# Storing attention's output turned and unscaled, and scaling it in the closing stage

## The chip, the cores and the metric

The kernel runs on one core of one Trainium2 chip. The metric is the device time of one execution in microseconds (us), as the median of several executions. Besides those there is one profiled execution, from which every row below comes.

## The reference

Two layers of a small model on x of shape (4, 1024, 256). The first layer is attention (16 heads of width 16) gated by a mixture of eight experts; the second is a linear recurrence gated by a feed-forward part. What matters here:

```
xn = layernorm(x)
q, k, v = xn Wq, xn Wk, xn Wv                  # 16 heads of width 16
a = softmax(causal(q k^T / 4));  o = a v       # per head
s = o Wout
g = silu(moe(xn));   x = x + s * g             # 8 experts, top 2, capacity 1280
xn = layernorm(x)
s = recurrence(xn W_in + b_in) C + xn D
g = silu(ffn(xn));   x = x + s * g
```

Softmax divides by the sum of its weights. The kernel takes that sum as a 17th column of v that is all ones, so the product with v gives 16 unscaled outputs and one sum per head and token.

## The kernel before

There are four blocks, one after the other, with every engine meeting between them: `build_project`, `build_attend`, `build_experts`, `build_finish`. Each engine has its own instruction list, written out by hand in order, and waits on semaphores. Nothing is reordered at run time, so an instruction that waits holds up all behind it on its engine. Issues of transfers by SyncE (SP) and indirect transfers by GpSimd (POOL) are part of those lists.

**Attention** works on 16 units (4 batch rows by 4 quads of heads). A unit has 12 slots (`NS`): 4 for the first 512 queries (half 0), 8 for the second (half 1). In a slot TensorE makes four score matrices (L918), which ScalarE exponentiates (L964) and GpSimd masks, and the products with v of two slots earlier (L899, into `outps`); beside them it makes four tiles of scores of a later unit (L873), from which VectorE takes the row maxima (L989, L993; the splitting of the maxima, L1005 to L1020, follows in slots 7 and 8). When a half is complete, ScalarE copies `outps` into `outT` (L958, in slot 6 for half 0 and slot 2 of the next unit for half 1). `outT` holds 17 rows per head by 512 tokens. One slot later, in `turn_out`, TensorE turns it with four transposes into `small` (L887); another slot later, in `normalise`, VectorE takes the reciprocal of the sums (L1026) and multiplies (L1029), and SyncE stores the rows (L791). `turn_max` (L879) shares the bank `small`. SyncE also loads the next units' operands (13 transfers in slot 2) and the turned maxima (slot 9, L775).

**Experts.** For each of eight experts TensorE makes gate and up products, then the down product in five row tiles (`down`). Between them it turns the next expert's queue tiles (`turn_queue`, L1224): tile t may be turned only when VectorE has split tile t-2 (`qlo`, L1345). VectorE then also splits the next weights (L1340).

**Closing stage** (`first` of `build_finish`). For eight chunks of 512 tokens: SyncE loads the attention rows (L1524), TensorE turns them (`turn_attn`, L1604), ScalarE rounds them into `ahi` (`attn_hi`, L1696), VectorE makes the rest `alo` (`attn_lo`, L1780), TensorE multiplies by Wout (`project`, 24 products) and ScalarE keeps the result (L1700). GpSimd gathers the experts' answers of the first two chunks (`gather`, a copy L1564 and eight indirect transfers L1569), then runs `front(0)`: a power (L1575) for the layernorm and a multiply (L1578). VectorE's list has, among its `attn_lo`, the mixing of the answers (`mix`), `add_first(0)` after the one of chunk 4, the variance after chunk 5's, and after chunk 6's `root(0)` and `scale_rows(0)`, which wait for GpSimd's power; chunk 7's follows them. When all eight projections are kept, TensorE turns the first normalised chunk (`turn_xn`, L1626), and eight steps of the recurrence and the feed-forward part follow.

## Time and profile before

| | |
|---|---|
| median of 3 runs | 1394.89 us (1394.78 to 1396.25) |
| time of the profiled execution | 1390.35 us |
| its span, first to last instruction | 1388.6 us |
| TensorE busy over the span | 1249.5 us (90%) |
| VectorE | 1006.1 us (72%) |
| ScalarE | 701.1 us (50%) |
| GpSimd | 338.7 us (24%) |
| mean granted TensorE clock | 0.956 of full speed |

Busy shares are averages over four stages with different limits; attention runs from about 217 to 692 us, the experts to 1072 us, the closing stage's preparation from 1073 to 1120 us. What a change in a stage is worth must be read from that stage.

### The profile page before, as it was taken

What the parts mean: (1) busy time and instruction counts of PE and PEld (TensorE: products, weight loads), DVE (VectorE), ACT (ScalarE), POOL (GpSimd) and SP (SyncE); (2) the same over time, 40 slices, a digit from 0 to 9 for tenths busy, and PEclk for the clock granted to TensorE, in tenths of its full rate; (3) what the DMA queues carried; (4) which work ended last, traced back from release to release, by engine and by line L of the source; (5) the groups of instructions that cost most, each with busy time, mean ns of one, the idle gap of its engine ahead of it and who ended that gap; (6) DMA issues with size and microseconds to landing.
All of it is one profiled execution on the core that took longest, in us unless ns stands there. A gap on an engine that the chain in (4) does not pass through costs nothing. (4 is left out here: it accounts for less than half of the span.)

```text
span 1388.6 us, 23173 instructions
## 1 busy us (share of the span) xinstructions
PE 1249.5 (90%) x8203; PEld 885.3 (64%) x8203; DVE 1006.1 (72%) x2607; ACT 701.1 (50%) x1462; POOL 338.7 (24%) x378
## 2 busy tenths in 40 slices
PE   6777547999999999999789999999978789999997
PEld 6666412333333333333289999999967778888887
DVE  7799967999999999988045564555633478888873
ACT  3355302777777777787644454455523433333332
POOL 1066471112111122277400000000030444444110
PEclk9999855999999999999989999999989899999999
DMA  8067798354566446621133123331220712222100
GB/s 299 2 154 177 162 157 166 51 79 63 75 85 87 67 63 84 84 66 52 56 141 129 50 92 118 130 129 39 103 99 32 219 31 62 69 69 70 37 16 31
DMA packets 119443, 128.28 MB, mean 92 GB/s; under 512 B 45140, under 2 KB 96022, under 8 KB 119328
## 3 DMA queue, kind: packets, MB, share of 16 engines
q1 hardware_dynamic: 112704, 112.37, 35.6%
q0 software_dynamic: 6144, 13.65, 3.6%
q10 hardware_dynamic: 480, 0.79, 0.4%
q8 instruction: 65, 1.06, 0.3%
q14 instruction: 50, 0.41, 0.1%
HBM read 85.08 MB, written 44.43 MB: 93 GB/s over the span
## 5 line engine op out<-in xcount | busy, mean ns | idle before, releaser
L964 ACT ACTIVATE probs<-scoreT 128x512 f32<-128x512 f32 (+3 forms) x768 | 329.1, 496 | 127.4 <-PE scoreT L918 122.0
L873 PE MATMUL score<-kst,qst 96*128 96x512 bf16 (+3 forms) x768 | 253.1, 345 | 28.8 <-DMA vst<-v_rows 22.7
L989 DVE CUSTOM_DVE_ANT_0 score<-score,queue 128x512 f32<-128x512 f32 (+3 forms) x512 | 245.4, 506 | 42.1 <-PE score L873 36.4
L918 PE MATMUL scoreT<-qst,kst 99*128 99x512 bf16 (+3 forms) x768 | 240.6, 333 | 10.1 <-issue 6.0
L918 PEld LDWEIGHTS scoreT<-qst,kst 99*128 99x128 bf16 x768 | 74.7, 99 | 189.8 <-ACT probs L964 135.1
L993 DVE TENSOR_REDUCE rowmax<-score 128x1 f32<-128x512 f32 x256 | 175.6, 686 | 6.8 <-PE score L873 6.7
L899 PE MATMUL outps<-probs,vst 128*17 128x512 f32 (+3 forms) x1536 | 161.9, 493 | 2.4 <-POOL probs L839 1.7
L839 POOL TENSOR_SCALAR_AFFINE_SELECT probs<-probs 128x512 f32<-128x512 f32 x128 | 81.9, 640 | 330.7 <-ACT probs L964 330.6
L873 PEld LDWEIGHTS score<-kst,qst 96*128 96x128 bf16 x768 | 76.1, 99 | 92.0 <-DMA vst<-v_rows 23.1
L1300 ACT CAST hhi<-hidden 128x320 fp32r<-128x320 f32 x128 | 59.0, 461 | 125.4 <-DVE hidden L1355 125.4
L1359 DVE TENSOR_TENSOR hlo<-hidden,hhi 128x320 fp32r<-128x320 f32 x128 | 65.1, 509 | 77.8 <-ACT hhi L1300 77.8
L1355 DVE TENSOR_TENSOR hidden<-act_out,ups 128x320 f32<-128x320 f32 x128 | 62.3, 487 | 62.7 <-ACT act_out L1296 40.3
L1206 POOL TENSOR_SCALAR fresh<-fresh 128x1536 f32<-128x1536 int32 x2 | 8.2, 4096 | 327.6 <-DMA fresh<-in_L_attn_Wout 327.6
L1725 ACT CAST fhhi<-fhidden 128x512 fp32r<-128x512 f32 x48 | 29.8, 621 | 86.3 <-DVE fhidden L1857 86.3
L989 DVE DVE_READ_ACCUMULATOR2_ANT rowmax<- 128x1 f32 x512 | 72.7, 142 | 0.0
L107 PE MATMUL yps<-split,fhhi 128*128 128x256 f32 x224 | 65.0, 290 | 6.8 <-DVE fhlo L1780 4.6
L1569 POOL DMA_INDIRECT answer<-answers,index x64 | 63.4, 991 | 23.5 <-issue 17.1
L819 POOL DMA_INDIRECT queues<-xn_all,slots x64 | 63.1, 986 | 15.5 <-issue 14.1
L899 PEld LDWEIGHTS outps<-probs,vst 128*17 128x17 f32 x1536 | 25.8, 95 | 62.8 <-ACT probs L964 45.8
L108 PE MATMUL yps<-split,fhlo 128*128 128x256 f32 x224 | 64.3, 287 | 0.0
L109 PE MATMUL yps<-split,fhhi 128*128 128x256 f32 x224 | 64.2, 287 | 0.0
L1296 ACT ACTIVATE act_out<-gps 128x320 f32<-128x320 f32 x128 | 55.5, 433 | 5.4 <-PE gps L109 5.4
(287 smaller groups left out, 3226.8 us busy)
## 6 DMA issues: line engine op xcount, KB each, us to landing
qk_parts<-parts SPq DMA_DIRECT2D x32, 384.0 KB, 2.7
qst<-qk_parts SPq DMA_DIRECT2D x96, 128.0 KB, 7.4
kst<-qk_parts SPq DMA_DIRECT2D x90, 128.0 KB, 7.9
fresh<-in_L_ffn_wg SPq DMA_DIRECT2D x8, 1024.0 KB, 7.1
fresh<-in_L_ffn_wu SPq DMA_DIRECT2D x8, 1024.0 KB, 9.1
raw<-in_L_ffn_wd SPq DMA_DIRECT2D x8, 1024.0 KB, 11.3
queues<-zeros SPq DMA_DIRECT2D x10, 512.0 KB, 7.1
queue<-queues SPq DMA_DIRECT2D x8, 640.0 KB, 5.1
```

Of the source, the lines that this page charges most:

```text
L107: nc.tensor.matmul(out, left[0], right[0], start=first, stop=False)
L108: nc.tensor.matmul(out, left[1], right[0], start=False, stop=False)
L109: return nc.tensor.matmul(out, left[0], right[1], start=False, stop=last)
L839: nc.gpsimd.affine_select(out=tile, in_=tile, compare_op=ALU.is_ge, fill=0.0, base=0, pattern=[[0, 4], [1, P]], channel_multiplier=-1).the ...
L873: nc.tensor.matmul(bank[:, 0:width], qst[q][0:STACK, h, qt * P:(qt + 1) * P], kst[q][0:STACK, h, k0:k0 + width], start=True, stop=True).th ...
L899: mm = nc.tensor.matmul(outps[32 * h:32 * h + VW, off:BANK], vst[q][:, j, h * VW:(h + 1) * VW], probs[s % 3][:, h, off:BANK], start=j == 0 ...
L918: nc.tensor.matmul(scoreT[m % NTURNED][:, off:BANK], kst[q][:, h, j * P:(j + 1) * P], qst[q][:, h, qc * BANK + off:(qc + 1) * BANK], start ...
L964: nc.scalar.activation(probs[s % 3][:, h, off:BANK], scoreT[m % NTURNED][:, off:BANK], ACT.Exp).then_inc(exp_done, 1)
L989: nc.vector.tensor_tensor_reduce(out=bank, in0=bank, in1=causal[:, BANK - width:BANK], scale=1.0, scalar=-3e38, op0=ALU.add, op1=ALU.max, ...
L993: nc.vector.tensor_reduce(top, bank, AX.X, ALU.max).then_inc(max_done, 1)
L1359: nc.vector.tensor_tensor(hlo[:, f, cols], hidden[n % 2][:, :], hhi[:, f, cols].bitcast(F32), ALU.subtract).then_inc(hlo_done, 1)
L1569: nc.gpsimd.indirect_dma_start(answer[k][s][:, t, :], None, g.answers, bass.IndirectOffsetOnAxis(ap=index[s][:, k, t:t + 1], axis=0)).then ...
```

## The change

In attention, `turn_out` and `normalise` are gone, with their buffers. SyncE stores `outT` as it is: for each half eight transfers, for each of four heads one of 16 rows by 512 tokens into `attn_t` (head channel by token) and one of the row of sums into `weight_sums`. ScalarE's copy into `outT` now also waits for the stores of the unit before. `turn_max` waits for `max_copied` and no more for `normalise`.

In the experts' block the sums (16 by 4096 values, laid out as 128 by 512) are loaded once; after the first expert's gate and up products VectorE takes one reciprocal of all of them; SyncE stores the result into `shares`, ahead of the first expert's rows.

In the closing stage each chunk loads the turned output, and the reciprocals in two transfers that repeat each head's row on 16 partitions. GpSimd multiplies the two (`scale_attn`, 128 by 1024 values, once for each of eight chunks, between and behind its gathers and ahead of `front(0)`). `turn_attn` is gone; ScalarE and VectorE read the scaled output from SBUF instead of PSUM. The loads of chunk n wait for `alo_done` of chunk n-2 instead of its turning. `TAIL`, the number of slots that run on past a unit, falls from 5 to 4, which moves GpSimd's late sends and the splitting of the first expert's weights one slot earlier in the last batch row.

```diff
-TURN_OUT = {TPC + LAG + 1: 0, LAG + 1: 1}
-NORMALISE = {TPC + LAG + 2: 0, LAG + 2: 1}
+KEEP_OUT = {TPC + LAG + 1: 0, LAG + 1: 1}
-TAIL = LAG + 3
+TAIL = LAG + 2
...
-        small = psum("small", [P, TPC, P])
-        smallb = small[:, 0, :].bitcast(BF16)
+        small = psum("small", [P, P])
+        smallb = small[:, :].bitcast(BF16)
...
+        KEPT = 16 * 2 * 4
         def slots(eng, slot):
...
-                    if s in NORMALISE:
-                        qc = NORMALISE[s]
+                    if s in KEEP_OUT:
+                        qc = KEEP_OUT[s]
-                            sp.wait_ge(heads_step, PRIME + ((i * QUADS + done) * 2 + qc + 1) * 2)
+                            sp.wait_ge(out_copied, PRIME + (i * QUADS + done) * 2 + qc + 1)
-                            sp.dma_start(g.attn_rows[bass.ds(row * L + qc * BANK, BANK), 4 * DH * q:4 * DH * (q + 1)].rearrange(
-                                "(t p) c -> p t c", p=P), heads[qc][:, :, :]).then_inc(heads_out[qc], 16)
+                            tokens = bass.ds(row * L + qc * BANK, BANK)
+                            for h in range(4):
+                                head = 4 * q + h
+                                sp.dma_start(g.attn_t[head * DH:(head + 1) * DH, tokens],
+                                             outT[qc][32 * h:32 * h + DH, :]).then_inc(out_kept[qc], 16)
+                                sp.dma_start(g.weight_sums[head:head + 1, tokens],
+                                             outT[qc][32 * h + DH:32 * h + VW, :]).then_inc(out_kept[qc], 16)
...
-                    sp.wait_ge(heads_out[qc], PRIME + 16 * B * QUADS)
+                    sp.wait_ge(out_kept[qc], PRIME + KEPT * B * QUADS)
             @block.gpsimd
...
                 def turn_max(u):
-                    pe.wait_ge(heads_step, PRIME + (2 * u - 1) * 2)
+                    pe.wait_ge(max_copied, PRIME + u)
-
-                def turn_out(u, qc):
-                    pe.wait_ge(out_copied, PRIME + 2 * u + qc + 1)
-                    pe.wait_ge(heads_step, PRIME + (2 * u + qc) * 2)
-                    for t in range(TPC):
-                        mm = nc.tensor.transpose(small[:, t, :], outT[qc][:, t * P:(t + 1) * P], g.ident[:, :])
-                    mm.then_inc(out_turned, 1)
                 def values(u, q, s):
...
-                    if s in TURN_OUT and exists(i, unit - TURN_OUT[s]):
-                        if s == LAG + 1:
-                            pe.wait_ge(max_copied, PRIME + u + (1 if exists(i, unit) else 0))
-                        turn_out(u - TURN_OUT[s], TURN_OUT[s])
...
                     if s in COPY_OUT and exists(i, unit - COPY_OUT[s]):
+                        act.wait_ge(out_kept[half], PRIME + KEPT * (u - half))
...
-                def normalise(u, qc):
-                    turned = small[:, :, :].rearrange("p t (h c) -> p (t h) c", h=4)
-                    over = recip[:, :, :].rearrange("p t h -> p (t h)")
-                    dve.wait_ge(out_turned, PRIME + 2 * u + qc + 1)
-                    nc.vector.reciprocal(over, turned[:, :, DH]).then_inc(heads_step, 1)
-                    dve.wait_ge(heads_step, PRIME + (2 * u + qc) * 2 + 1)
-                    dve.wait_ge(heads_out[qc], PRIME + u * 16)
-                    nc.vector.tensor_tensor(heads[qc][:, :, :].rearrange("p t (h c) -> p (t h) c", h=4),
-                                            turned[:, :, 0:DH], over.unsqueeze(2).broadcast_to([P, TPC * 4, DH]),
-                                            ALU.mult).then_inc(heads_step, 1)
-
                 def slot(i, k):
-                    if s in NORMALISE and exists(i, unit - NORMALISE[s]):
-                        normalise(u - NORMALISE[s], NORMALISE[s])
-
...
+        sums = sb("sums", [P, H * N // P])
...
-                    else:
+                    if e == 0:
+                        sp.wait_ge(sums_turned, PRIME + 1)
+                        sp.dma_start(g.shares.rearrange("h (a t) -> (h a) t", a=P // H), sums[:, :]).then_inc(sums_out, 16)
+                    if not more:
...
                 def first():
+                    sp.dma_start(sums[:, :], g.weight_sums.rearrange("h (a t) -> (h a) t", a=P // H)).then_inc(sums_in, 16)
+                sp.wait_ge(sums_out, PRIME + 16)
...
+                    if e == 0:
+                        dve.wait_ge(sums_in, PRIME + 16)
+                        nc.vector.reciprocal(sums[:, :], sums[:, :]).then_inc(sums_turned, 1)
...
-        attn = [state[s][:, :, :].rearrange("p c (a d) -> p (c a) d", d=D) for s in range(2)]
+        attn = state
+        shares = two("shares", [P, KC, CHUNK])
-        attn_ps = [tps, gate_bank]
...
                 def load_attn(n, s):
-                    sp.wait_ge(attn_turned, PRIME + n - 1)
-                    sp.dma_start(attn[s][:, :, :], g.attn_rows[rows_of(n), :].rearrange("(t p) d -> p t d", p=P)).then_inc(attn_in[s], 16)
+                    sp.wait_ge(alo_done, PRIME + n - 1)
+                    sp.dma_start(attn[s][:, :, :], g.attn_t[:, rows_of(n)].rearrange("(c p) t -> p c t", p=P)).then_inc(attn_in[s], 16)
+                    for c in range(KC):
+                        heads = g.shares[c * P // DH:(c + 1) * P // DH, rows_of(n)]
+                        sp.dma_start(shares[s][:, c, :], heads.unsqueeze(1).broadcast_to([P // DH, DH, CHUNK])).then_inc(attn_in[s], 16)
                 def load_x(n, s):
...
+                def scale_attn(n, s, i):
+                    pool.wait_ge(attn_in[s], PRIME + 16 * (1 + KC) * (i + 1))
+                    nc.gpsimd.tensor_tensor(attn[s][:, :, :], attn[s][:, :, :], shares[s][:, :, :], ALU.mult).then_inc(attn_scaled, 1)
+
                 def first():
+                    scale_attn(0, 0, 0)
                     gather(0, 0, 0)
+                    scale_attn(1, 1, 0)
+                    scale_attn(2, 0, 1)
+                    scale_attn(3, 1, 1)
                     gather(1, 1, 0)
+                    for n in range(B, 2 * B):
+                        scale_attn(n, n % 2, n // 2)
                     front(0, 0, 0)
...
             @block.tensor
             def _(pe):
-                def turn_attn(n, s, i):
-                    pe.wait_ge(attn_in[s], PRIME + 16 * (i + 1))
-                    pe.wait_ge(alo_done, PRIME + n - 1)
-                    for t in range(TPC):
-                        for c in range(KC):
-                            mm = nc.tensor.transpose(attn_ps[s][:, c, t * P:(t + 1) * P], attn[s][:, t, c * P:(c + 1) * P], g.ident[:, :])
-                    mm.then_inc(attn_turned, 1)
-
                 def rows_product(out_ps, hi, lo, w, chunks, tiles=range(TPC)):
...
                 def first():
-                    turn_attn(0, 0, 0)
-                    for i in range(0, B - 1):
-                        for s in range(2):
-                            turn_attn(i * 2 + s + 1, 1 - s, turn(s, i))
-                            project(i * 2 + s, s)
-                    turn_attn(2 * B - 1, 1, B - 1)
-                    for s in range(2):
-                        project(2 * B - 2 + s, s)
+                    for n in range(2 * B):
+                        project(n, n % 2)
...
                 def attn_hi(n, s):
-                    act.wait_ge(attn_turned, PRIME + n + 1)
+                    act.wait_ge(attn_scaled, PRIME + n + 1)
-                    nc.scalar.copy(ahi[s], attn_ps[s][:, :, :]).then_inc(ahi_done, 1)
+                    nc.scalar.copy(ahi[s], attn[s][:, :, :]).then_inc(ahi_done, 1)
                 def keep_projection(n, s):
...
                 def attn_lo(n, s):
-                    nc.vector.tensor_tensor(alo[s], attn_ps[s][:, :, :], ahi[s].bitcast(F32), ALU.subtract).then_inc(alo_done, 1)
+                    nc.vector.tensor_tensor(alo[s], attn[s][:, :, :], ahi[s].bitcast(F32), ALU.subtract).then_inc(alo_done, 1)
                 def add_first(n, s, i):
...
-    g.attn_rows = nc.dram_tensor("attn_rows", [N, D], F32, kind="Internal").ap()
+    g.attn_t = nc.dram_tensor("attn_t", [H * DH, N], F32, kind="Internal").ap()
+    g.weight_sums = nc.dram_tensor("weight_sums", [H, N], F32, kind="Internal").ap()
+    g.shares = nc.dram_tensor("shares_t", [H, N], F32, kind="Internal").ap()

```

## Rows read from the trace of the kernel before

**Rows 1.** The stretches view: busy time of each engine, clock, transfers.
```profile
300.00:400.00 100.00, 99.26 (x700) 35.58 (x703) 91.97 (x319) 75.79 (x180) 16.48 (x26) 1.00 0.58 78
...
1085.00:1091.00 6.00, 5.94 (x31) 5.94 (x32) 1.93 (x6) 0.47 (x1) 4.23 (x7) 0.56 0.85 249
...
1076.00:1078.50 2.50, 1.39 (x7) 1.39 (x8) 0.00 (x0) 0.00 (x0) 1.46 (x2) 0.50 1.07 369
```
Columns: from:to and length, busy us (instructions) of PE, PEld, DVE, ACT and POOL, granted clock, share of the transfer engines, GB/s.

**Rows 2.** Who waited for whom, 245 to 600 us.
```profile
DVE score L989 <- PE score L873: 21.0, 51, 0.5
```
Columns: who waited <- for whom: us in total, times, longest.

**Rows 3.** TensorE in order of time, about two calls of `turn_out`.
```profile
307.49 0.60 PE L887 MATMUL small<-ident,outT 128*128 128x128 f32 x4
307.93 0.38 PE L918 MATMUL scoreT<-qst,kst 99*128 99x512 bf16 x1
...
336.00 0.60 PE L887 MATMUL small<-ident,outT 128*128 128x128 f32 x4
```
Columns: start, length in us, engine, line, operation, and in brackets the idle time before.

**Rows 4.** The tile `heads`: duration in ns (minimum, median, maximum).
```profile
L1029 DVE TENSOR_TENSOR heads<-small,recip x32: 423/425/426, 251.4 to 691.9; 128x256 f32<-128x256 f32 x32
```

**Rows 5.** Reciprocals in the grouped view: busy us, mean ns of one.
```profile
L1026 DVE RECIPROCAL recip<-small 128x16 f32<-128x16 f32 x32 | 8.1, 255 | 32.9 <-PE small L887 32.9
...
L558 DVE RECIPROCAL row<-total 128x32 f32<-128x32 f32 x1 | 0.4, 354 | 0.0
```

**Rows 6.** All engines in order of time, the end of attention.
```profile
690.30 0.59 ACT L958 COPY outT<-outps 128x512 f32<-128x512 f32 x1 [1.42 <-PE outps L899]
...
692.40 0.36 SPq L791 DMA_DIRECT2D attn_rows<-heads  x1
```

**Rows 7.** Issue of the turned maxima in ns; landing of the L791 stores.
```profile
L775 SPq DMA_DIRECT2D qst<-maxturned x48: 514/590/626, 217.5 to 660.3; - x48
...
DMA to landing us min/median/max: 1.9/1.9/2.5
```

**Rows 8.** The end of the first expert's gate and up products.
```profile
735.09 0.75 DVE L1345 TENSOR_TENSOR qlo<-tps,qhi 128x256 fp32r<-128x256 f32 x2
...
736.65 0.38 PE L1224 MATMUL tps<-ident,queue 128*128 128x128 f32 x2
```

**Rows 9.** GpSimd in order of time, the first gather and its end.
```profile
1075.70 0.19 POOL L1564 COPY index<-slots 128x8 uint32<-128x8 uint32 x1 [46.12 <-issue]
...
1086.56 0.13 POOL L1589 MEMSET rstd_power<- 128x4 f32 x1
1110.95 1.06 POOL L1575 TENSOR_TENSOR power<-fvar,rstd_power 128x4 f32<-128x4 f32 x1 [13.21 <-DVE fvar L1808]
```

**Rows 10.** GpSimd's multiply of 128 by 1024 values, ns.
```profile
L1578 POOL TENSOR_TENSOR side<-fxn,dmat x8: 2417/2786/2793, 1114.3 to 1333.8; 128x1024 f32<-128x1024 f32 x8
```

**Rows 11.** Loads of attention rows (L1524, 512 KB each), and the first turning.
```profile
DMA to landing us min/median/max: 3.7/4.7/8.9
1077.11 1.97 PE L1604 MATMUL ftps<-ident,state 128*128 128x128 f32 x8 [7.49 <-DMA state<-attn_rows]
```

**Rows 12.** GpSimd and VectorE in order of time, 1143 to 1147 us.
```profile
1143.89 2.79 POOL L1578 TENSOR_TENSOR side<-fxn,dmat 128x1024 f32<-128x1024 f32 x1 [2.30 <-DVE fxn L1827]
...
1143.73 0.68 DVE L1862 TENSOR_TENSOR fhlo<-fhidden,fhhi 128x512 fp32r<-128x512 f32 x1
...
1146.06 1.17 DVE L1862 TENSOR_TENSOR fhlo<-fhidden,fhhi 128x512 fp32r<-128x512 f32 x1
```

**Rows 13.** The steps of a chunk in the closing stage, and the stage's end.
```profile
L1696 ACT CAST fhhi<-ftps x4: 993/1016/1026, 1082.7 to 1106.7; 128x1024 fp32r<-128x1024 f32 x4
L1780 DVE TENSOR_TENSOR fhlo<-ftps,fhhi x4: 1217/1222/1226, 1083.8 to 1110.7; 128x1024 fp32r<-128x1024 f32 x4
1119.59 1.10 PE L1626 MATMUL ftps<-ident,fxn 128*128 128x128 f32 x8 [1.10 <-ACT projected L1700]
```

**Rows 14.** The first projection: its first product, and the copy behind it.
```profile
1085.06 0.58 PE L107 MATMUL yps<-split,fhhi 128*128 128x256 f32 x1 [4.56 <-DVE fhlo L1780]
...
1090.53 1.02 ACT L1700 COPY projected<-yps 128x1024 f32<-128x1024 f32 x1 [5.94 <-PE yps L109]
```

More of the change, by code:

```diff
@@ L705, in build_attend @@
         outT = [sb(f"outT{n}", [P, BANK], F32) for n in range(2)]
-        recip = sb("recip", [P, TPC, 4], F32)
-        heads = [sb(f"heads{n}", [P, TPC, 4 * DH], F32) for n in range(2)]
         score = [psum(f"score{n}", [P, BANK]) for n in range(NSCORE)]
@@ L737, in build_attend @@
         out_copied = sem("out_copied")
[L738 to L740 removed]
+        out_kept = [sem(f"out_kept{n}") for n in range(2)]
         LOADS = 2 * len(TERMS) + 1
         MAXSTEPS = 6
+        KEPT = 16 * 2 * 4
         def slots(eng, slot):
```

8 lines of the change are left out of this document (4 added, 4 removed).

## The prediction

> **What bounds the kernel now.** I read the stretches first, then the waits inside the stage that loses work, then all engines in order of time where the stages meet, and last the stage that gains work, because the page's busy shares mix four stages.
>
> In attention TensorE is busy 99.3 of 100 us and VectorE 92.0, at full clock [rows 1]. VectorE is the one that waits: 21.0 us of 355 for scores [rows 2]. So TensorE's list sets the pace, with VectorE close behind. One unit takes 336.00 - 307.49 = 28.5 us [rows 3]. In the closing stage the engines take turns: chunk by chunk turn, round, subtract, multiply, keep. It ends when TensorE turns the first normalised chunk at 1119.6 us [rows 13]; behind that TensorE is full again, so what this stage gains or loses moves the end.
>
> **Attention.** A call of turn_out holds TensorE from 307.49 to 307.93, so 0.43 to 0.44 us, and the next score product starts right behind it [rows 3]. There are 32 calls. The last is not in the stream but in the tail (below), so 31 x 0.43 = 13.3 us go, if nothing else holds each slot. VectorE loses 0.255 + 0.425 = 0.68 us per half [rows 4, 5], 21.1 us over 31 halves, so it keeps its distance and does not become the bound. Upper end: were VectorE the true pacemaker, its 21 us would be the gain. Lower end: if a wait for scores or exponentials takes back most of each gap, 5 us. I take 13.3, since the products stand back to back on both sides of the call.
>
> What is added is hidden. SyncE issues 8 stores per half instead of 1. At the 0.36 us of the old store to the 0.59 us of the turned maxima [rows 6, 7] this is 2.9 to 4.7 us, twice in a unit of 28.5 us; with 13 loads and three rows of maxima (1.8 us) its list is some 18 us long. Behind the stores of half 0, which can start when the copy of slot 6 is done, stand the turned maxima of slot 9, about three slots of 2.4 us later, or 7 us: they fit. Behind those of half 1 stands nothing until slot 7. ScalarE's new wait asks for stores issued a whole unit earlier, with a landing of 1.9 us [rows 7]: no cost. Without this cover each late store would hold ScalarE's copy, and with it the next products with v, for up to 4 us.
>
> **The tail of attention.** Before, the last copy starts at 690.30 and ends at 690.9; turning and scaling follow, the store is issued at 692.40 and lands 1.9 us later, at 694.3 [rows 6, 7]. After, the eight stores start at 690.95. With 7 intervals of 0.36 to 0.59 us the last is issued at 693.5 to 695.1 and lands at 695.4 to 697.0. SyncE must see it before the block ends. Cost 1.1 to 2.7, taken 1.8 us (intervals of 0.46).
>
> **The reciprocal in the first expert.** From 16 to 32 values per partition a reciprocal goes from 255 to 354 ns, 6.2 ns a value [rows 5]; 512 values take 0.354 + 480 x 0.0062 = 3.3 us. By an elementwise operation's rate the bound below is 0.7 us. It stands ahead of VectorE's split of the next queue tile, which now starts at 735.09 and takes 0.38; TensorE turns the third tile at 736.65 [rows 8]. After, the split ends at about 738.9 and TensorE stands still until 739.0: 2.3 us, none at the lower bound, since there is 1.1 us of slack. The rest of VectorE's list here has more slack than that. The load of the sums is long in, and the store of the reciprocals delays only row stores.
> VectorE: DVE Perf Modes (the Trainium skill, section on the fixed hardware budget) says reciprocal runs as an iterative divide with a repeat count of 8. Eight times the 1.2 ns a value of the subtraction in rows 13 would be 4.9 us, the stall 3.9 and the whole sum +18.4; the rows' own slope is five times, and by it the sum stays +16.8.
>
> **The closing stage.** GpSimd gets eight multiplies of 128 x 1024. Its own multiply of this shape takes 2.42 to 2.79 us [rows 10]; I take 2.6. They stand among two gathers of 1086.56 - 1075.70 = 10.9 us [rows 9]. A load is now three transfers and 1 MB instead of 0.5 MB. Alone, 0.5 MB lands in 3.7 us at best [rows 11]. The other 0.5 MB adds 1.4 us at the 369 GB/s that the stage's transfers reach [rows 1]; so 5.1, taken 5.2 us. Rounding takes 1.0, subtracting 1.2 [rows 13], a hand-over 0.1.
> Step by step: the first multiply starts when the first load is in, 1077.1 [rows 11] plus 1.4 = 1078.4 (the old start was the landing), and ends 1081.0. Gather to 1092.0. Multiplies of chunks 1 and 2 to 1097.2. Chunk 3's load waits for alo of chunk 1.
> Here a wait appears that the old stage did not have. At 1143.89 GpSimd starts a multiply until 1146.68. VectorE's subtraction of two SBUF operands at 1146.06 takes 1.17 instead of 0.68 [rows 12], that is, it ends as if it had started when GpSimd was through. Before, attn_lo read one operand from PSUM; now it reads both from SBUF, beside multiplies. So alo of chunk 1 starts at 1097.2 and not 1095.7 and is done at 1098.5. The load lands at 1103.7, multiply 3 ends 1106.3, the second gather 1117.3, multiplies 4 and 5 at 1122.5. Alo of 4 is held until then and ends 1123.8; load 6 lands 1129.0; add_first takes VectorE 2.5 us, alo of 5 ends 1127.6, load 7 lands 1132.8. Multiply 6 ends 1131.6; multiply 7, disputing the way with alo of 6, ends at about 1136.0. The power takes 1.1 [rows 9], root and scale_rows 2.2, alo of 7 1.3: 1140.6. Its projection takes 5.4 us at the low level of the clock, 1.2 GHz, as the first one did [rows 1, 14] (0.56 mean in that stretch, after TensorE had mostly waited), or 2.8 at 2.4 GHz; keeping it, 1.1. turn_xn starts at 1144.6 to 1147.0 instead of 1119.6: 25 to 27.4 us later, taken 26.
> SBUF — State Buffer (the Trainium skill, section "SBUF: two separate sides") says that a VectorE operation with two SBUF inputs and a GpSimd operation that reads SBUF exclude each other for the whole instruction. The trace agrees, by the 1.17 us. Without the rule the chain comes out 2.5 us shorter, with it as worked out.
> Bounds. Below: GpSimd's own work without any wait for loads, 8 x 2.6 + 21.8 + 1.1 from 1078.4, is 1122.1, then 2.2 + 1.3 + 2.8 + 1.1 gives 1129.5, or 10 us later than before. Above: loads of 6.5 us and a low clock in all of it, 32.
>
> **The sum.** -13.3 + 1.8 + 2.3 + 26 = +16.8 us. The profiled execution took 1390.35 us around its span of 1388.6; it would take 1407.2. The median of the runs is 1394.89, 4.5 above; with the same difference I predict 1411.7 us.
>
> **The rivals.**
> 1. VectorE paces attention. For it: 92 of 100 us busy. Against: it waits for scores. The stage gains 21, the net is +9, time 1404.
> 2. Attention gives almost nothing back: the freed slots fill with waits for exponentials. For it: three score banks couple the engines tightly. Against: products back to back about the call. Gain 5, net +25, time 1420.
> 3. Not slower: the loads are always in ahead of GpSimd, so the closing stage costs only its floor of 10. For it: the gathers cover two of the loads. Against: three chunks' loads wait for an alo two chunks back. Net -13.3 + 4.1 + 10 = +0.8, time 1395.7. The stage must cost under 12 us for the kernel not to be slower, and under 6.4 to be faster.
> 4. GpSimd's spans are rough, and its multiply is in truth as cheap as VectorE's subtraction, 1.2 us. 8 x 1.4 = 11.2 less leaves +5.6, time 1400.5. Against: the held subtraction shows the multiply at work until the end of its span [rows 12].
> 5. Late stores hold the copies in attention: 1 us a half would be +32, time 1440.
>
> **How the numbers follow.** No change that a measurement can tell means within 0.2%, 2.8 us. Chances: forecast 0.56, rival 1 0.12, 2 0.09, 3 0.13, 4 0.05, 5 0.05. Slower: 0.56 + 0.12 + 0.09 + 0.05 + 0.05 = 0.87. Rival 3 stands at +0.8 by its own price, and with attention between its ends of -5 and -21 on either side; I give same 0.06 and faster 0.07 of it. The forecast's own range is 1405 to 1420, by the clock of one projection, 2.5 us of held subtractions, the loads' times and the bounds of tail and reciprocal. The 8 in 10 range reaches to rivals 1, 2 and 4 and leaves out 3 and 5, 0.18: 1398 to 1422.
>
> **What would show it.** Attention's unit at 27.6 us instead of 28.5, with TensorE still full. The last of eight stores at about 694. A reciprocal of 3.3 us at 735 on the old scale, and a gap of 2.3 us ahead of a queue turning. GpSimd full or waiting for loads between 1078 and 1136, multiplies of 2.6 us, and turn_xn some 26 us after its old place relative to the stage's start. Wrong would make it: loads that never end a wait, a subtraction unhindered by the multiplies, a unit shorter than 27.3 or longer than 28.2 us.

## The result, and the profile after

The kernel with the change takes 1414.95 us (median of four runs, 1412.38 to 1416.25); the kernel before, beside it on the same chip, 1394.84 us (four runs, 1394.23 to 1396.25). The ratio is 1.014 (95% interval 1.0122 to 1.0159): slower by 20 us, where I forecast 17. The profiled execution took 1413.78 us around a span of 1412.0, at a mean clock of 0.924 (before 1390.35, 1388.6 and 0.956).

To compare stages I cut both spans at the same events: the first and the last copy into `outT`, the first turning of the queue, SyncE's first load of the closing stage, and `turn_xn` of the first chunk. Where the expectations below have 379.4 and 79.9 us, they rounded the starts first.

| stage, us | before | after | difference | forecast |
|---|---|---|---|---|
| up to the first copy of attention | 245.8 | 246.9 | +1.1 | 0 |
| attention, first to last copy | 444.5 | 430.0 | -14.5 | -13.3 |
| last copy to the first queue turning | 7.4 | 8.1 | +0.7 | +1.8 |
| experts, to the first closing load | 375.5 | 379.5 | +4.0 | +2.3 |
| closing load to `turn_xn` | 46.4 | 79.8 | +33.4 | +26 |
| rest | 269.0 | 267.7 | -1.3 | 0 |
| span | 1388.6 | 1412.0 | +23.4 | +16.8 |

**Attention.** The stretches view (columns as in [rows 1]), and below it ScalarE in order of time, three copies into `outT`:

```profile
300.00:400.00 100.00, 99.24 (x700) 33.75 (x702) 91.80 (x313) 76.75 (x186) 17.77 (x28) 1.00 0.56 79
```

```profile
301.94 0.58 ACT L949 COPY outT<-outps 128x512 f32<-128x512 f32 x1
320.55 0.58 ACT L949 COPY outT<-outps 128x512 f32<-128x512 f32 x1
329.49 0.58 ACT L949 COPY outT<-outps 128x512 f32<-128x512 f32 x1
```

The first and third are one unit apart: 27.55 us, where before it was 28.5 [rows 3]. TensorE is as full as in [rows 1], and VectorE, though it lost two operations a half, is still busy 91.8 us of 100. The stores show nowhere as a wait of any size.

**The tail.** All engines in order of time:

```profile
676.88 0.59 ACT L949 COPY outT<-outps 128x512 f32<-128x512 f32 x1 [1.41 <-PE outps L893]
677.50 0.31 SPq L790 DMA_DIRECT2D attn_t<-outT  x1
...
680.64 0.28 SPq L792 DMA_DIRECT2D weight_sums<-outT  x1
682.30 0.40 SPq L1171 DMA_DIRECT2D raw<-in_L_ffn_wd  x1
...
684.97 1.11 PE L1210 MATMUL tps<-ident,queue 128*128 128x128 f32 x4 [8.14 <-POOLq L1185]
```

The eighth store is issued 3.76 us after the copy began; before, the only store was issued after 2.1 us [rows 6]. SyncE's first issue of the next block (L1171) follows 1.66 us after that last store; before it followed 2.85 us after the only one (695.25 after 692.40).

**The reciprocal.** VectorE and TensorE in order of time, and the stretches view behind it:

```profile
722.40 3.35 DVE L1355 RECIPROCAL sums<-sums 128x512 f32<-128x512 f32 x1
725.66 0.69 DVE L1331 TENSOR_TENSOR qlo<-tps,qhi 128x256 fp32r<-128x256 f32 x2
726.08 0.69 PE L1210 MATMUL tps<-ident,queue 128*128 128x128 f32 x2 [1.97 <-DVE qlo L1331]
```

```profile
727.00:731.00 4.00, 4.00 (x26) 4.00 (x26) 3.88 (x3) 2.05 (x3) 0.00 (x0) 0.69 0.20 67
```

TensorE stands for 1.97 us, and its turning then takes 0.69 us and not the 0.38 of [rows 8], which is the low of its two levels, 1.2 GHz. The mean granted clock is 0.69 in the stretch behind it, with TensorE full, and the next turning comes 4.65 us after this one (730.73). The standing and the low level do not always go together. In the kernel of experiment 3 below TensorE stands as long, at 1.00 before and after (720 to 740 us), and the next turning comes 3.14 us later:

```profile
724.35 0.44 PE L1210 MATMUL tps<-ident,queue 128*128 128x128 f32 x2 [1.96 <-DVE qlo L1331]
...
727.49 0.38 PE L1210 MATMUL tps<-ident,queue 128*128 128x128 f32 x2
```

**The closing stage.** GpSimd in order of time (its transfers of a gather left out):

```profile
1073.69 2.34 POOL L1581 TENSOR_TENSOR state<-state,shares 128x1024 f32<-128x1024 f32 x1 [52.98 <-DMA shares<-shares_t]
1075.97 0.19 POOL L1556 COPY index<-slots 128x8 uint32<-128x8 uint32 x1
...
1087.86 2.36 POOL L1581 TENSOR_TENSOR state<-state,shares 128x1024 f32<-128x1024 f32 x1
1091.91 2.86 POOL L1581 TENSOR_TENSOR state<-state,shares 128x1024 f32<-128x1024 f32 x1 [1.69 <-DMA shares<-shares_t]
...
1099.81 2.40 POOL L1581 TENSOR_TENSOR state<-state,shares 128x1024 f32<-128x1024 f32 x1 [5.00 <-DMA shares<-shares_t]
1102.15 0.19 POOL L1556 COPY index<-slots 128x8 uint32<-128x8 uint32 x1
...
1112.90 4.65 POOL L1581 TENSOR_TENSOR state<-state,shares 128x1024 f32<-128x1024 f32 x2
1125.95 2.35 POOL L1581 TENSOR_TENSOR state<-state,shares 128x1024 f32<-128x1024 f32 x1 [8.39 <-DMA shares<-shares_t]
1131.79 2.37 POOL L1581 TENSOR_TENSOR state<-state,shares 128x1024 f32<-128x1024 f32 x1 [3.50 <-DMA shares<-shares_t]
1134.12 1.06 POOL L1567 TENSOR_TENSOR power<-fvar,rstd_power 128x4 f32<-128x4 f32 x1
```

This is nearly the chain I had drawn: multiply, gather, two multiplies, a wait for loads, multiply, gather, two multiplies, two waits for loads. One wait is new, 1.69 us ahead of chunk 2's multiply. All multiplies but that one (2.86) take less than the 2.6 us I gave them. The waits are longer: for chunk 6 GpSimd stands 8.39 us, for chunk 3 5.00. SyncE in order of time shows when those loads were issued (chunks 2, 3, 6 and 7):

```profile
1083.30 0.37 SPq L1513 DMA_DIRECT2D state<-attn_t  x1
...
1092.58 0.37 SPq L1513 DMA_DIRECT2D state<-attn_t  x1
...
1118.67 0.36 SPq L1513 DMA_DIRECT2D state<-attn_t  x1
...
1123.36 0.36 SPq L1513 DMA_DIRECT2D state<-attn_t  x1
```

From issue to the multiply that waits for it: 1091.91 - 1083.30 = 8.6, then 7.2, 7.3 and 8.4 us. I had 5.2 for each. The very first, from 1064.45, took 9.2, so that the chain starts 4.0 us late. That difference is most of what the stage costs above the forecast.

Chunk 2's load was also issued late, 18.9 us after the stage's first load, where by the terms of my working (multiply ended at 1081.0 on the old scale, then rounding and subtracting) it goes out after about 10. ScalarE shows why:

```profile
1080.81 0.20 ACT L1736 ACTIVATE decay<-vecs 128x2 f32<-128x2 f32 x1 [16.17 <-DMA dmat<-in_L_attn_D]
```

Its first instruction of the stage, the exponential of a constant, waits for loads that stand behind the longer ones in SyncE's list. The multiply of chunk 0 was through at 1076.03, its rounding starts at 1080.91.

### The profile page after: what moved, and what is told of

It is laid out like the page before. It is cut to its first block and busy times, and to the rows that moved or that the text cites. A ratio compares the mean times of both kernels' runs of the same rounds, so it can differ in the third digit from the quotient of the medians.

```text
span 1412.0 us, 22937 instructions
## 1 busy us (share of the span) xinstructions
PE 1234.5 (87%) x8011; PEld 871.7 (62%) x8011; DVE 995.5 (71%) x2544; ACT 699.1 (50%) x1462; POOL 358.9 (25%) x386
## 5 line engine op out<-in xcount | busy, mean ns | idle before, releaser
L107 PE MATMUL yps<-split,fhhi 128*128 128x256 f32 x224 | 66.7, 298 | 39.7 <-DVE fhlo L1768 37.5
L107 PEld LDWEIGHTS yps<-split,fhhi 128*128 128x128 f32 x224 | 45.8, 204 | 41.4 <-DVE fhlo L1768 38.4
L109 PE MATMUL yps<-split,fhhi 128*128 128x256 f32 x224 | 65.8, 294 | 0.0
```

Of the source, the lines that this page charges most:

```text
L107: nc.tensor.matmul(out, left[0], right[0], start=first, stop=False)
L109: return nc.tensor.matmul(out, left[0], right[1], start=False, stop=last)
```

## The experiments

Spans are of the one profiled execution; a time without interval is a single run. Where the same stage was run again unchanged its length repeats to a microsecond in attention (429.0 to 430.1 us), and to about three in the experts (377.1 to 380.3) and in the closing stage (79.8 to 82.3).

**1 and 2. Which engine paces attention.** The kernel after, with one half of the removed work put back in each case.

```diff
+                for t in range(TPC):
+                    mm = nc.tensor.transpose(small[:, t, :], outT[qc][:, t * P:(t + 1) * P], g.ident[:, :])
+                mm.then_inc(out_turned, 1)
```

> The changed kernel, with TensorE's four transposes per half put back into attention (into the small bank, read by nothing); VectorE's reciprocal and multiply stay out. If TensorE's list paces attention: the unit goes from 27.55 us back to 28.4 to 28.5, the stretch from the first to the last copy of outT from 430.0 to about 444 us, the kernel to about 1427 us. If VectorE's two operations were the pace: the unit stays at 27.6 us and the kernel at 1414.

```diff
+                nc.vector.reciprocal(over, turned[:, :, DH]).then_inc(heads_step, 1)
+                dve.wait_ge(heads_step, PRIME + (2 * u + qc) * 2 + 2)
+                nc.vector.tensor_tensor(heads[...], turned[:, :, 0:DH], over..., ALU.mult).then_inc(heads_step, 1)
```

> The changed kernel, with a reciprocal of 128x16 and a multiply of 128x256 per half put back on VectorE in attention, at their old places (on a constant tile, their result is read by nothing); TensorE's transposes stay out. If TensorE's list paces attention: unit 27.55 to 27.65 us, kernel 1414 to 1416. If VectorE paces it: unit 28.4 us or more, kernel about 1427.

Nothing reads the results of this added work, though in the first kernel ScalarE's copy also waits for the turning; in the second the work is on a constant tile. Measured: 1426.61 us with TensorE's transposes, attention 439.7 us, a unit 28.34; 1423.25 us with VectorE's two operations, attention 441.7, a unit 28.36. Each alone gives back most of the gain: 9.6 and 11.7 of 14.5 us. The waits view (who waited <- for whom: us in total, times, longest), first of the one with the transposes, then of the one with VectorE's work, both from 245 to 600 us:

```profile
DVE score L992 <- PE score L875: 30.2, 76, 1.0
...
PEld score L875 <- DVE rowmax L996: 5.2, 12, 0.4
PEld score L875 <- DVE rowmax L992: 3.8, 12, 0.3
```

```profile
DVE score L984 <- PE score L878: 21.3, 51, 1.0
...
PEld score L878 <- DVE rowmax L984: 13.5, 55, 0.4
PEld score L878 <- DVE rowmax L988: 10.3, 24, 0.4
PEld small L884 <- DVE maxparts L1015: 10.1, 13, 0.8
```

With the transposes, VectorE waits for scores for 30.2 us and TensorE's weight loads for row maxima for 9.0: TensorE leads. With VectorE's work, TensorE's weight loads wait 23.8 us for row maxima and 10.1 for the split maxima, and VectorE 21.3 us for scores: VectorE leads more often, neither all the time. What follows: the old kernel had two lists of nearly the same length coupled at every tile. Taking VectorE's part alone off it gains 4.9 us in the stage, TensorE's alone 2.8, both together 14.5; in the units looked at it is 0.17, 0.15 and 0.96 us.

**3, 4 and 5. The loads of the closing stage.** Three variants of the kernel after: without the multiplies (the output stays unscaled), with the second operand loaded from distinct rows of `attn_t` and not from repeated rows of `shares` (as many bytes, wrong factors), and without the loads of shares (the factor is a constant one, set by GpSimd ahead of its first multiply in 1.8 us).

```diff
-                    nc.gpsimd.tensor_tensor(attn[s], attn[s], shares[s], ALU.mult).then_inc(attn_scaled, 1)
...
-                    act.wait_ge(attn_scaled, PRIME + n + 1)
+                    act.wait_ge(attn_in[s], PRIME + 16 * (1 + KC) * (n // 2 + 1))
```

> The changed kernel without GpSimd's eight multiplies in the closing stage (the output stays unscaled); the loads of the output and of the repeated reciprocals stay, and ScalarE waits for them directly. If GpSimd's list, multiplies locked in between gathers of 11 to 12 us, makes the loss: the stage from SyncE's first load to turn_xn falls from 79.8 us to 55 to 60, held only by loads of 7 us on every second chunk. If the loads alone make it: it stays above 70 us.

```diff
-                        heads = g.shares[c * P // DH:(c + 1) * P // DH, rows_of(n)]
-                        sp.dma_start(shares[s][:, c, :], heads.unsqueeze(1).broadcast_to([P // DH, DH, CHUNK]))...
+                        sp.dma_start(shares[s][:, c, :], g.attn_t[c * P:(c + 1) * P, rows_of(n)])...
```

> The changed kernel, with the two loads of repeated reciprocals per chunk replaced by two loads of the same 256 KB each whose 128 rows are all different (rows of the unscaled output, so the output is scaled by the wrong factors). GpSimd's multiplies stay. If it is the repetition of one row on 16 partitions that slows a load: the later loads land in about 5.2 us instead of 7.2 to 8.6, at over 300 GB/s instead of 150 to 200, and the stage from SyncE's first load to turn_xn takes about 72 us instead of 79.9. If it is the bytes and the number of transfers: landing and stage stay as they are.

```diff
-                    for c in range(KC):
-                        heads = g.shares[c * P // DH:(c + 1) * P // DH, rows_of(n)]
-                        sp.dma_start(shares[s][:, c, :], heads.unsqueeze(1).broadcast_to([P // DH, DH, CHUNK]))...
```

> The changed kernel without the loads of the repeated reciprocals: the factor tiles are set once to 1 (the output stays unscaled), GpSimd's eight multiplies stay. A load is then one transfer of 0.5 MB again. If the load's time is made by what was added to it: first multiply 3 to 4 us earlier, later loads 4 us instead of 7 to 8.5, stage 79.8 -> about 66 us. If the loads cost the same however they are made up (a fixed latency): stage above 77 us.

| | time, us | closing stage, us | against 79.8 |
|---|---|---|---|
| no multiplies | 1402.72 | 70.8 | -9.1 |
| distinct rows | 1405.84 | 72.9 | -6.9 |
| no loads of shares | 1407.2 | 67.3 | -12.6 |

The second operand's bytes alone are not what costs: with as many bytes from distinct rows the stage is 7 us shorter. From a load's issue to the multiply that waited for it went 5.7, 5.7 and 6.0 us there, and 6.2 for the first, nearer the 5.2 of the forecast, where the kernel after has 7.2 to 8.6 and 9.2. The transfers view of the kernel after, 1118.5 to 1126.5 in 40 equal slices (busy tenths, then GB/s), spans the load of chunk 6, issued at 1118.67 with its two share transfers at 1119.08:

```profile
DMA  0000019656589999774464545453499866799999
GB/s 0 0 0 0 0 20 133 113 143 195 164 328 379 440 358 389 266 225 123 143 205 164 195 164 215 184 195 143 154 174 164 113 154 164 276 358 369 420 389 369
```

and the same view of the kernel with distinct rows, 1112 to 1124:

```profile
DMA  0000697999898974100086999989978699996320
GB/s 0 0 0 0 116 307 300 314 403 314 246 314 294 416 260 164 55 20 0 7 191 246 348 369 362 307 253 314 246 246 287 232 294 335 372 376 236 109 92 24
```

In the first, after 1.2 us at 266 to 440 GB/s there are 3.4 us at 113 to 225, with the transfer engines mostly busy only four to six tenths; in the second (slices of 0.3 us) the plateau is at 246 to 416 until nearly all of the load has moved, and a thin tail follows until the multiply starts at 1118.01. That the slow stretch is the share transfers is read from the order of issue; that these cost 7 us is shown by the exchange, a single run, but 6.9 to 9.4 us under the four runs of this stage unchanged.

Whether the repetition itself slows them is not shown, for the exchange changed a second thing. The pattern of the repeated rows has 8 heads as its outermost dimension, that of the distinct rows 128 rows. The semaphore of a chunk's loads shows the difference: it counts 48 completions a chunk with distinct rows, 16 for each of three transfers, but 34 in the kernel after, which leaves 9 for each transfer of shares, and one of the 9 comes 1.0 us after issue, ahead of the rest. And the 2 KB packets of the slow stretch are no slower (means of 0.09 to 0.12 us over 1122.1 to 1124.1) than those of the other plateau (0.08 to 0.13). This speaks for shares carried by about half of the 16 engines rather than for rows that are slow to read. A pattern of repeated rows with a longer outermost dimension would tell the two apart; it was not tried.

Neither the multiplies nor the loads alone are the whole: without multiplies the stage still takes 24 us more than before, since ScalarE now waits for the shares itself, and its own first instruction, the exponential of a constant, waited 22.70 us for constants that had landed 9.4 us after SyncE's start in the kernel before. Without the share loads, but with the eight multiplies, the stage takes 20.9 us more than before. ScalarE of the kernel without multiplies, in order of time:

```profile
1084.29 0.20 ACT L1725 ACTIVATE decay<-vecs 128x2 f32<-128x2 f32 x1 [22.70 <-DMA dmat<-in_L_attn_D]
...
1123.63 1.04 ACT L1673 CAST fhhi<-state 128x1024 fp32r<-128x1024 f32 x1 [4.53 <-DMA shares<-shares_t]
```

**6. The multiplies on VectorE**, one chunk ahead of its subtraction, so that GpSimd only gathers.

```diff
+                def scale_attn(n, s):
+                    dve.wait_ge(attn_in[s], PRIME + 16 * (1 + KC) * (n // 2 + 1))
+                    nc.vector.tensor_tensor(attn[s], attn[s], shares[s], ALU.mult).then_inc(attn_scaled, 1)
```

> The changed kernel with the eight multiplies of the closing stage on VectorE, each behind the subtraction of the chunk before, instead of on GpSimd; loads as in the changed kernel. If GpSimd's list is a third of the loss: the two held subtractions of 2.3 us go back to 1.2, no multiply stands behind a gather, and the stage takes 73 to 76 us (70.8 without multiplies, plus four multiplies of 1.2 us on the way). If VectorE's list, with mixing and layernorm in it, is no better: 79 us or more.

Measured: 1415.47 us, stage 79.6: nothing gained, against my expectation. VectorE in order of time shows why the test did not reach the question:

```profile
1088.33 0.17 DVE L1882 TENSOR_SCALAR decay<-decay 128x2 f32<-128x2 f32 x1 [37.30 <-ACT decay L1726]
1088.53 1.22 DVE L1758 TENSOR_TENSOR state<-state,shares 128x1024 f32<-128x1024 f32 x1
```

VectorE's first instruction of the stage is a change of sign behind ScalarE's exponential, which waited 22.36 us for the same constants. The multiplies now stood behind that. One hold had only been exchanged for another.

**10 and 11. The same without the wait for constants.** The exponential is moved behind the first four chunks and the change of sign behind VectorE's part of the eight, once in the kernel after, once in experiment 6.

```diff
                 def first():
-                    act.wait_ge(vecs_in, PRIME + 64)
-                    nc.scalar.activation(decay[:, :], vecs[:, 2, :], ACT.Exp).then_inc(decay_step, 1)
                     attn_hi(0, 0)
                     projections(0, B // 2)
+                    act.wait_ge(vecs_in, PRIME + 64)
+                    nc.scalar.activation(decay[:, :], vecs[:, 2, :], ACT.Exp).then_inc(decay_step, 1)
```

> The kernel after, with one thing moved: ScalarE takes the exponential of log_A behind the first two chunks' projections and VectorE its change of sign behind its part of the stage, so neither waits for the constants before chunk 0. If the loads together with GpSimd's list hold the stage, the wait for the constants only hid behind them: GpSimd's second multiply stays at 14 us behind the first, and the stage keeps 78 to 81 us (79.9 after). If ScalarE's early wait for the constants were the hold, chunk 0 would be rounded about 5 us earlier and the stage would take 73 to 76 us.

> The same move together with the eight multiplies on VectorE, so that neither GpSimd's list nor the constants can hold a chunk. The kernel with the multiplies on VectorE alone took 79.7 us for the stage, but there VectorE's first multiply stood behind the change of sign, 24 us after the stage began. If the loads are the only other hold, the stage takes what the kernel without multiplies took, 70.8 us, plus the 1.2 us multiplies that lie between load and rounding: 71 to 75 us, and GpSimd's list is worth 5 to 9 us when the constants are out of the way. If the loads alone fill it whatever the engine, it stays at 78 us or more, and GpSimd's list costs nothing of its own.

Measured: 1420.04 us with a stage of 83.1 us for the move alone, two microseconds above the first theory's band and far from the second's; 1411.81 us with a stage of 75.5 for both, half a microsecond above its band. So taking the early wait for constants away gained nothing while GpSimd multiplied. Chunk 2's load then goes out 13.9 us into the stage and not 18.9, but now the multiplies of chunks 1 and 2 stand back to back, the subtraction of chunk 1 beside them takes 2.27 us, and chunk 3's load goes out at 28.1 us as before the move. The move has a price as well: ScalarE's function table load of 1.28 us and the exponential now stand between chunks 4 and 5, which may be part of the 83.1. With the same move in both, the multiplies' place on GpSimd costs 7.6 us (83.1 less 75.5); against the kernel after it is 4.3, both from single runs of a stage that scatters by 2.5. VectorE of the last kernel, the first three multiplies:

```profile
1075.31 1.23 DVE L1758 TENSOR_TENSOR state<-state,shares 128x1024 f32<-128x1024 f32 x1 [25.05 <-DMA shares<-shares_t]
...
1083.82 1.23 DVE L1758 TENSOR_TENSOR state<-state,shares 128x1024 f32<-128x1024 f32 x1 [4.90 <-DMA shares<-shares_t]
...
1096.04 1.23 DVE L1758 TENSOR_TENSOR state<-state,shares 128x1024 f32<-128x1024 f32 x1 [8.61 <-DMA shares<-shares_t]
```

The waits shown are for loads.

**7. The reciprocal behind the splits** of the first expert, the store of the shares behind that expert's rows.

```diff
-                    if e == 0:
-                        dve.wait_ge(sums_in, PRIME + 16)
-                        nc.vector.reciprocal(sums[:, :], sums[:, :]).then_inc(sums_turned, 1)
...
+                        if e == 0:
+                            dve.wait_ge(sums_in, PRIME + 16)
+                            nc.vector.reciprocal(sums[:, :], sums[:, :]).then_inc(sums_turned, 1)
```

> The changed kernel with VectorE's reciprocal of all sums behind the splits for the second expert, where VectorE is idle for 5.8 us, and the store of the result behind the first expert's rows. If the reciprocal's place costs 2 us of standing and the low clock that follows it about 2 more: the experts' block goes from 379.4 back to 375.5 to 376 us, and the clock is not lowered about 38 us into it. If the added load and store cost as well: 377 us or more.

Measured: experts 375.7 us, against 379.5 after and 375.5 before. The cost of the reciprocal is gone: this kernel and the two of the next part, which contain the move, took 375.6 to 376.5 us there, the eight others with the early reciprocal 377.1 to 380.3. These eight tell its two parts from each other. TensorE's standing of 1.96 to 1.97 us is in all of them; in experiments 2 and 3 no low level follows it, and they took 377.1 and 377.8 us; in the six others and in the kernel after one does (0.96 over 725 to 765 us in each), and they took 379.3 to 380.3. So the standing costs about 2 us and the low clock 1.5 to 2 more. VectorE, then TensorE in order of time:

```profile
734.13 3.34 DVE L1361 RECIPROCAL sums<-sums 128x512 f32<-128x512 f32 x1
```

```profile
731.98 0.38 PE L1210 MATMUL tps<-ident,queue 128*128 128x128 f32 x2
```

The reciprocal is as long, but no turning waits for it. The run as a whole took 1416.79 us, since in it the untouched closing stage took 82.3 and the rest 270.2; one run cannot show a gain of 3.8 us in the total.

**8 and 9. Scaling where there is slack.** With these costs located, a way out is to scale inside the experts' block, where GpSimd computes nothing and VectorE has room. GpSimd's queue fetches each chunk of turned output and its shares, VectorE multiplies two chunks at the end of experts 1 to 4 (counted from 0), GpSimd's queue stores them into `attn_s`; the closing stage then makes one load a chunk, with nothing to scale or to turn. It contains experiment 7's move; the second also moves the exponential and the change of sign as above.

```diff
+                        if 1 <= e <= B:
+                            for n in (2 * e - 2, 2 * e - 1):
+                                b = n % 2
+                                dve.wait_ge(plain_in[b], 16 * (1 + KC) * (n // 2 + 1))
+                                nc.vector.tensor_tensor(plain[b], plain[b], over[b], ALU.mult).then_inc(plain_scaled, 1)
```

> Attention as in the changed kernel; the reciprocal behind the splits; the scaling moved into the experts' block: GpSimd's queue carries each chunk and its repeated reciprocals in and the scaled chunk out, VectorE multiplies two chunks at the end of each of the experts 2 to 5, where it is idle for 5.8 us. The closing stage loads the scaled and turned output, one transfer a chunk, with no multiply and no turning. If the loss of the change was the place of the scaling and nothing of the turned layout itself: attention 430, experts 375.5 to 377, closing stage 43 to 47 us, kernel about 1380 us, a ratio of 0.989 to the kernel before. If VectorE's multiplies or the carried transfers hold TensorE in the experts: experts 380 or more, kernel 1385 or more.

> As the kernel that scales in the experts' block, and in the closing stage ScalarE's exponential of log_A, which waits for four small loads of constants, stands behind the first projections and not ahead of the first chunk's rounding (VectorE's sign change of it at the end of its first part). If the wait for constants (9 us into the stage in the kernel before) holds the stage: 4 to 5 us less than its sister, about 1376 us. If the gathers and VectorE's mixing hold it anyway: no change within 1 us.

Measured: 1385.24 us (1384.37 to 1386.29), a ratio to the kernel before of 0.9942 (0.992 to 0.9963); and 1383.46 us (1382.03 to 1386.68), ratio 0.9937 (0.9912 to 0.9961). Both beat the kernel before and the kernel after; they are not told apart from each other. Experts take 375.6 and 376.5 us, so the eight multiplies and their 32 transfers are hidden there. The closing stage takes 52.9 and 52.6 us, not the 43 to 47 I expected. VectorE of experiment 8, then of experiment 9:

```profile
1080.36 1.29 DVE L1774 TENSOR_SCALAR answer<-answer,share 128x256 f32<-128x256 f32 x4 [5.08 <-DMA answer<-answers,index]
...
1106.25 3.12 DVE L1784 TENSOR_TENSOR fhlo<-state,fhhi 128x1024 fp32r<-128x1024 f32 x1 [0.41 <-ACT fhhi L1700]
```

```profile
1064.65 1.23 DVE L1784 TENSOR_TENSOR fhlo<-state,fhhi 128x1024 fp32r<-128x1024 f32 x1 [19.13 <-ACT fhhi L1700]
...
1077.37 1.33 DVE L1774 TENSOR_SCALAR answer<-answer,share 128x256 f32<-128x256 f32 x4 [8.69 <-DMA answer<-answers,index]
```

In experiment 9 the first subtraction starts 4.7 us after SyncE's first closing load, in experiment 8 10.5 us after it, yet VectorE then waits 8.69 us for the gathered answers, which are placed behind chunk 1 in its list, and the stage is no shorter. Moving that mixing further back was not tried.

Two more things lengthen this stage against the 46.4 us of the kernel before. The last subtraction now reads SBUF beside a multiply of GpSimd: 3.12 and 2.50 us where it took 1.22. And the clock is lower: 0.74 in experiment 8 (1062 to 1115) and 0.75 in experiment 9 (1060 to 1112), against 0.85 before (1073 to 1120). From first to last product the eight projections take 30.1 and 28.6 us together, against 25.3; the last one alone takes 4.4 us in experiment 8, where all but the first took 2.9 before. TensorE, with nothing to turn, is busy 30.9 of 53 us in experiment 8, where it was busy 34.6 of 47; whether that is why the clock is lower was not tested.

## Why the prediction was right, and where it was wrong

The direction and the range held, and 1414.95 lies 3.3 us above 1411.7. The chain of the closing stage held in the main, with its loads priced too low; the reason given for attention did not. That the time came so close is in part luck: the span was 6.6 us off, and half of that went by the difference between the profiled runs and their medians. Step by step:

- **Attention's gain, right in size (13.3 forecast, 14.5 measured), wrong in its cause.** I read TensorE as the pacemaker with VectorE close behind, by the 21.0 us that VectorE waits [rows 2] and the products back to back [rows 3]. The same view has the other direction too, TensorE's weight loads waiting for VectorE's row maxima, which I did not weigh:

```profile
PEld score L873 <- DVE rowmax L993: 7.4, 24, 0.4
PEld score L873 <- DVE rowmax L989: 5.9, 25, 0.3
```

  Experiment 2 refutes my reading: with TensorE's work gone and VectorE's kept, the unit stays at 28.36. The size came out, by luck, because both were removed together, and the smaller of the two reductions, TensorE's 0.87 us a unit against VectorE's 1.36, came close to the 0.96 measured. Had only TensorE's part been removed, the same reasoning would have promised 13.3 us where 2.8 came.
- **Stores and ScalarE's new wait, no cost: right.** The waits view of 245 to 600 us names no wait of ScalarE or SyncE for them.
- **The tail, +1.8 forecast, +0.7 measured.** The stores follow each other at 0.32 to 0.35 us, under my lower bound of 0.36, with one interval of 1.1 us among them; the eighth was issued 3.2 us after the copy was done, inside the forecast's 2.6 to 4.2. The term was mis-sized by 1.1 us: the last store is issued 1.66 us later than the only one before, but from it to SyncE's first issue of the next block go 1.66 us, where 2.85 went before. In the nine kernels with the same tail and nothing added to attention the stretch took 7.6 to 8.2 us, so the cost is 0.2 to 0.8.
- **The reciprocal, right in itself:** 3.35 us against 3.3. The slope of [rows 5] carries: (3.35 - 0.354) / 480 = 6.2 ns a value, and the estimate of 4.9 us from the repeat count of 8, which VectorE: DVE Perf Modes (the Trainium skill, section "First, the fixed hardware budget") gives, does not hold here. TensorE stood 1.97 us against 2.3. What I did not price is what followed: a granted clock of 0.69 with TensorE full, 0.96 over 725 to 765 us, which is 1.6 us of those 40. The stage lost 4.0 us, and experiment 7 takes 3.8 of it off; without the low level it lost 1.6 and 2.3 (experiments 2 and 3).
- **The closing stage, mis-sized: +26 forecast, +33.4 measured,** above the 32 that I had called its upper bound. The links were right but for chunk 2's load, which I had fully covered by the gather: ScalarE's wait for constants, a term that I put at nothing, sent it out late. In experiment 10, without that wait, the stage was no shorter. The term that failed is the load: 5.2 us by "the other 0.5 MB adds 1.4 us at the 369 GB/s". It took 7.2 to 9.2. The extra bytes are not carried like the others: their pattern has 8 heads outermost, each row of 512 shares read for 16 partitions, and it shows 9 completions a transfer instead of 16. Distinct rows in their place give back 6.9 us (experiment 4), about the 7.4 us that were missing; which of the two traits makes the cost stays open.
- **Multiplies and gathers, right within 10%:** 2.36 us for most (2.6 forecast), 11.9 and 10.8 us (10.9).
- **The held subtraction, right for chunk 4.** VectorE in order of time:

```profile
1116.37 2.27 DVE L1768 TENSOR_TENSOR fhlo<-state,fhhi 128x1024 fp32r<-128x1024 f32 x1 [11.84 <-ACT fhhi L1684]
...
1122.11 1.22 DVE L1768 TENSOR_TENSOR fhlo<-state,fhhi 128x1024 fp32r<-128x1024 f32 x1
...
1138.43 2.36 DVE L1754 COPY share<-weights 128x8 f32<-128x8 f32 x1
```

GpSimd's double multiply ends at 1117.55, and the first subtraction at 1118.64, as if it had started when GpSimd was through; the second, alone, takes 1.22. Even a copy of 128 by 8 values takes 2.36 us beside GpSimd's multiply L1570, where it takes 0.16 alone. The other one of my working, chunk 1's, was not held (1.23 us from 1091.32), as GpSimd was then waiting for chunk 2's load. By SBUF — State Buffer (the Trainium skill, section "SBUF: two separate sides") a VectorE operation with two SBUF inputs and a GpSimd operation that reads SBUF exclude each other for the whole instruction; the 2.27 us agree with it.

- **The last projection, between my two values.** It starts at 1138.57 and is kept from 1143.23, 4.7 us, between 2.8 at the high level and 5.4 at the low: part of it ran at each. The granted clock was 0.67 over 1062 to 1140.

Of the rivals, VectorE alone as pacemaker (21 us) and a gain of 5 us fell to the 14.5 measured, and so did the closing stage at 10 us and the late stores. The multiply of 1.2 us fell by the rows above. In the sum the errors were -1.2 in attention, -1.1 in the tail, +1.7 in the experts and +7.4 in closing: +6.8 in the span, with -0.2 of parts untouched by the change. The median moved by less, 20.1 us, because the kernel before was profiled 4.5 us under its median and the kernel after only 1.2.

## What to carry to other kernels

When a stage's two engines are both over nine tenths busy and coupled tile by tile, read the waits in both directions, and ask what a change takes from each. Here the gain of both cuts was about the lesser of the two, and a cut on one side alone was worth far less than its size. Price a load by the shape of its access pattern and the engines that carry it, not only by its bytes. A factor repeated over partitions is better applied where a stage has slack than loaded in a stage that waits for loads. And an experiment that frees one engine must be read for what its work now stands behind, before its zero is taken as an answer.

## What the runs showed of the hardware

- A load of 1 MB, half of it by a pattern of 8 rows of DRAM repeated for 16 partitions each, took 7.2 to 9.2 us from issue to use, with a stretch of 3.4 us at 113 to 225 GB/s and the transfer engines about half busy; with a row for each partition it took 5.7 to 6.2 us, mostly at 246 to 416. The first pattern shows 9 completions a transfer, the second 16. The exchange alone was worth 6.9 us.
- A standing of 1.97 us of a full TensorE was followed by a stretch with a granted clock of 0.69, and the stage lost 4.0 us in all. Before the standing the clock was 1.00 from 700 to 725 us, with TensorE busy 24.11 of 25 us. In two kernels of nine the same standing was followed by no low level, and the stage lost 1.6 and 2.3 us.
- A reciprocal of 128 by 512 values took 3.35 us, 6.2 ns a value above the small ones, where a multiply of twice as many took 1.22 us.
- A VectorE operation with SBUF operands that meets a multiply of GpSimd ends as if it had started when the multiply was through, however small it is: 2.36 us for a copy of 128 by 8 values that takes 0.16 alone, 2.27 and 3.12 for a subtraction of 1.22.
